# Thirty zero products of 256 columns in place of fifteen of 512, and three unread inputs laid out as one

**Trace summary.** The page is one execution under the profiler, slowest core; times in us unless marked ns, Lnnn a source line. Parts: engine busy times, 40 slices in busy tenths (PEclk is TensorE's granted clock), DMA queues, the critical chain, the costliest instruction groups (busy, mean ns, idle before and its releaser), DMA issues.

```text
span 103.1 us, 3123 instructions; the slowest of 8 cores (102.5 to 103.1 us)
## 1 busy us (share of the span) xinstructions
PE 98.1 (95%) x1223; PEld 80.2 (78%) x1223; DVE 75.0 (73%) x207; ACT 66.7 (65%) x129; POOL 47.6 (46%) x95
## 2 busy tenths in 40 slices
PE   5999989999999999989999999999999999999990
PEld 1359979999999856757677767565777999999990
DVE  1638968957677589999999897995805574866961
ACT  5197976792934252977577958969999942973100
POOL 6706474897397064285345541436084684200000
PEclk9999999999999999999999999999999999999999
DMA  2798998200000000000000000000000000000101
GB/s 53 122 208 273 349 159 189 57 6 0 0 6 3 0 6 3 0 0 6 0 6 0 6 0 0 6 0 3 6 0 0 0 6 0 0 0 0 51 0 51
DMA packets 2557, 4.07 MB, mean 40 GB/s; under 512 B 368, under 2 KB 1520, under 8 KB 2416
## 3 DMA queue, kind: packets, MB, share of 16 engines
q1 hardware_dynamic: 2544, 3.89, 15.8%
HBM read 3.63 MB, written 0.26 MB: 38 GB/s over the span
## 4 chain that ended last, share of the span: by engine, by line
PE 81%; DVE 13%; issue 2%; ACT 1%
PE ps L357 26%; PE ps L388 16%; PE ps L575 9%; PE ps L607 6%; PE ps L465 4%; PE ps L514 4%; DVE neg_max L1437 4%; PE ps L348 4%; DVE neg_max L1436 3%; PE ps L585 2%; DVE neg_max L1439 2%; PE ps L399 2%; PE ps L479 2%; PE ps L326 2%; PE ps L316 1%
## 5 line engine op out<-in xcount | busy, mean ns | idle before, releaser
L357 PE MATMUL ps<-xf_parts,up_parts 128*128 128x256 f32 x216 | 30.3, 290 | 0.0
L357 PEld LDWEIGHTS ps<-xf_parts,up_parts 128*128 128x128 f32 x216 | 27.2, 189 | 0.8 <-ACT probs_b L1118 0.6
L388 PE MATMUL ps<-c_downs,hid 128*128 128x128 f32 x144 | 17.9, 275 | 0.3 <-issue 0.3
L388 PEld LDWEIGHTS ps<-c_downs,hid 128*128 128x128 f32 x144 | 17.0, 192 | 0.6 <-issue 0.5
L1439 DVE TENSOR_REDUCE neg_max<-ps 128x2 f32<-128x768 f32 (+1 forms) x16 | 16.6, 1083 | 1.2 <-PE ps L479 1.2
L882 POOL TENSOR_TENSOR hid<-product,spread 128x512 f32<-128x512 f32 x10 | 12.8, 1284 | 8.5 <-DVE product L1360 4.0
L1118 ACT ACTIVATE probs_b<-ps 128x1024 f32<-128x1024 f32 (+1 forms) x16 | 14.1, 921 | 2.7 <-PE ps L514 2.6
L1360 DVE TENSOR_TENSOR product<-ps,act 128x512 f32<-128x512 f32 x16 | 10.8, 683 | 2.0 <-PE ps L357 2.0
L1084 ACT ACTIVATE act<-ps 128x512 f32<-128x512 f32 (+1 forms) x20 | 10.6, 559 | 1.7 <-PE ps L357 1.5
L465 PE MATMUL ps<-stacked 32*128 32x256 f32 (+1 forms) x96 | 9.8, 316 | 0.6 <-ACT stacked L1104 0.2
L465 PEld LDWEIGHTS ps<-stacked 32*128 32x128 f32 x96 | 6.2, 183 | 4.1 <-DVE neg_max L1439 1.4
(11 more groups left out here) (124 smaller groups left out, 172.2 us busy)
## 6 DMA issues: line engine op xcount, KB each, us to landing
c_rows<-in_rows SPq DMA_DIRECT2D x1, 1026.0 KB, 15.1
probs_b<-in_w_up SPq DMA_DIRECT2D x4, 256.0 KB, 5.9
c_late<-in_late SPq DMA_DIRECT2D x1, 512.0 KB, 12.3
c_downs<-in_downs SPq DMA_DIRECT2D x1, 320.0 KB, 9.3
x_all<-in_x SPq DMA_DIRECT2D x2, 128.0 KB, 4.9
c_downs<-in_downs SPq DMA_DIRECT2D x1, 256.0 KB, 10.5
probs_b<-in_w_up SPq DMA_DIRECT2D x1, 128.0 KB, 4.1
out<-x_all SPq DMA_DIRECT2D x1, 128.0 KB, 1.9
```

The lines of the kernel that those rows point to most:

```text
L357: last = mm(bank[:, i * HALF:(i + 1) * HALF], up_parts[a][:, ch, side, :], xf_parts[n][:, b, :], start=(e == 0), stop=(e == len(UP_TERMS) ...
L388: last = mm(out, hid[:, k % HID_SLOTS, j * HALF + i * P:j * HALF + (i + 1) * P], c["w_down"][:, UNITS[u][j], :], start=first, stop=(u == N ...
```

**Timings so far.**

| | us |
|---|---|
| time, median of 3 runs | 107.25 (106.67 to 107.63) |
| the profiled execution's own time | 105.81 |
| its span, slowest core (core 1) | 103.1 |
| spans of the 8 cores | 102.5 to 103.1 |
| TensorE busy | 98.1 (95% of the span) |
| VectorE, ScalarE, GpSimd busy | 75.0, 66.7, 47.6 |
| chain that ended last: TensorE | 81% of the span |
| chain that ended last: VectorE | 13% of the span |
| zero products (line 607), busy | 5.9 in 15 products |

**Reference program.**

```python
x = x + 0.5 * ffn(layernorm(x))
x = x + attention(layernorm(x))      # 16 heads of 8, causal, rotated queries and keys
x = x + 0.5 * ffn(layernorm(x))

def ffn(x):                          # x: tokens x 128
    scores = softmax(x @ Wg.T)       # 16 experts, the best 2 kept
    h = gated(einsum('td,edh->teh', x, W1))      # gated(u, g) = u * silu(g)
    z = einsum('te,teh,ehd->td', cw, h, W2)      # cw: kept scores, 0 elsewhere
    return z + gated(x @ Ws1) @ Ws2
```

**Change tried.** Each zero product of 512 columns becomes two of 256 columns, both into the first 256 columns of the same bank; the calls and their places stay. In the table of inputs, the three arrays `ident_bf`, `sel` and `mask_bf` are laid side by side as one input, for which no tile is set aside on the chip and no transfer is issued.

```diff
 PACKS = {"first": (F32, [("wg", NE), ("rank", HT * NE)]),
          "downs": (F32, [("w_down", NCH * D)]),
+         "selectors": (BF16, [("ident_bf", P), ("sel", NPAIR * P), ("mask_bf", P)]),
...
         for pack, (dt, parts) in PACKS.items():
+            if pack == "selectors":
+                continue
             packs[pack] = sb("c_" + pack, list(t[pack].shape), dt)
...
                 zeros = warm.bitcast(BF16)
-                for _ in range(count):
-                    mm(bank, zeros[:, 0:P], zeros, start=True, stop=True)
+                for half in range(2 * count):
+                    mm(bank[:, 0:HALF], zeros[:, 0:P], zeros[:, 0:HALF], start=True, stop=True)
```

**Predicted.** The prediction took TensorE's own queue to bound the start of the kernel. Added loads and starts, counted as 0.2 us, and the inputs, worth 0, on top of the time before gave 107.45 us, range 106.5 to 108.4 us.

**After the run.** Faster: a run takes 0.61% less time than it did.

The changed kernel took 105.6 us, median of 22 executions (105.1 to 108.07); the kernel before, run beside it on the same chips, took 106.7 us, median of 22 (105.6 to 116.23; the three in the table ahead of the prediction are among them). The ratio is 0.9939, with a 95% interval of 0.9912 to 0.9965: 0.6% faster, 0.65 us. The ratio leaves out executions far above their kernel's fastest, which is why it is nearer to 1 than the two medians are.

What follows compares the result with a forecast made beforehand.

Steps and rivals of the forecast that it cites:

- TensorE is never idle from 1.25 us on, so what the zero products take is on the path, with no slack.: At the start, the waits run through TensorE's queue; the zero products end about when xn is written, 5.86 us.
- Each of the thirty short products costs more than half a long one: Zero products at the start: 22 times 16 ns plus 8 times 8 ns, 0.4 us at most, 0.2 us counted.
- The price of 8 ns: Extra per 256-column product with its own load: 115 ns against 107 ns for half a long one.
- The inputs laid out as one are worth 0: Three inputs laid out as one: no transfer reads them before or after, so worth 0.
- The clock might rise later, or sooner, with the shorter products.: At the start: later adds 1.7 us, 109.3 us (slower by over 1%: 0.16); sooner saves up to 0.5 us (faster: 0.13).
- The time is the chain's change added to the time before.: Whole kernel: added loads and starts lengthen TensorE's chain at the start, 0.2 us counted, giving 107.45 us.
- the term for the loads: Fifteen added weight loads and starts among the zero products: 0.4 us at most, 0.2 us after later waits on VectorE.

**Why the prediction missed.**

The main cause of the gain is outside the changed products. Splitting them adds thirty instructions to TensorE's program, fifteen weight loads and fifteen products, and so its tenth and last instruction fetch of 16 KB starts at 96.7 to 97.7 us on every core, under the last products. Before, its place lay so near the end of the program (27 recorded instructions ahead of it, in place of 50 or more) that in the profiled execution the trace shows none on four cores, two had it at 98.6 and 98.7 us, and two only after the output was written, at 104.5 and 104.9 us; the execution's time, 105.81 us, is the landing of the latter (106.12 us less a constant 0.31, fitted here, that gives the profiled executions of three other programs of that length to 0.01 us). With thirty satisfied waits on TensorE in place of the split, products untouched, the kernel took 105.73 us, ratio 0.992 (0.9885 to 0.9956); with the split kept and thirty instructions dropped elsewhere in TensorE's program it took 106.96 us, ratio 0.9975 (0.992 to 1.003), and the late fetches were back. Executions with 2.3 us or more outside the longest span were 3 of 10 to 13 of 23 in each program of the old length that ran ten times or more, and none of 46 in the three longer programs.

The steps of the prediction:

- *TensorE is never idle from 1.25 us on, so what the zero products take is on the path, with no slack.* Half right. On core 1 of both kernels it is so. On three of eight cores after, TensorE waited 0.25 to 0.49 us for the normalised tile behind the zero products, and on one before 0.20 us.
- *Each of the thirty short products costs more than half a long one, by 16 ns at the lower clock (22 of them) and 8 ns at the higher (8), 0.4 us in all, of which 0.2 count.* Wrong in size, a term of the sum that was mis-sized: 22 products of 256 columns took 4.87 us where 11 of 512 took 4.87, and 8 took 1.04 us where 4 took 1.03. The cost is 0.00 and 0.01 us. The products start 213 to 214 ns apart in place of 426 to 427 at the lower clock, and 109 to 110 ns apart in place of 216 at the higher. The price of 8 ns came from products in the middle of the kernel with their own data; it was then doubled for the lower clock with no row behind the doubling. The Trainium skill, page "TensorE: Matmul & The Clock Gate", section "Wait — 56ns, not 53.3ns?", has matmuls back to back start N / 1.2 GHz apart at the lower clock and about 2.5 ns over N / 2.4 GHz at the higher. The first agrees with these distances, by which the split is free; the second gives, as an estimate, 4 × 2.5 = 10 ns for the four products more behind the transposes, and the trace has 0.01 us.
- *The inputs laid out as one are worth 0.* Right: with that alone 106.45 us, ratio 1.0004 (0.9952 to 1.0056).
- *The clock might rise later, or sooner, with the shorter products.* Neither shows. It rises at a moment that differs by core in both kernels: the first stretch of zero products took 4.25 to 4.87 us before and 4.05 to 4.88 us after. The granted clock reads 1.00 through all of it, though the products run at both levels, so it does not show this rise.
- *The time is the chain's change added to the time before.* This is the step that failed: the forecast of 0.2 us slower put the change of everything outside the chain at nothing, without a reason. The sum treated what lies between span and time as fixed; in the profiled executions it went from 2.7 to 2.1 us while the longest span went from 103.1 to 103.4. The profile and the times before had both numbers, 105.81 for the execution and 103.1 for its span, and the question why 2.7 us lay between them was not put. The thirty instructions were counted only as work at the start, not as thirty places by which everything behind them moves in the program.
- The forecast of 107.45 us was also 0.2 us above a median of three, 107.25; over 22 executions the kernel before has 106.7. Of the 1.85 us between forecast and result, 0.55 are this, 0.2 the term for the loads, and 1.1 the fetch, as the medians of all executions have it (106.7 to 105.6); by the ratio of 0.9939 the fetch is worth 0.65 us. So a part of the miss was bad luck in the three executions that the forecast started from.

What stays open: why the fetch, once its place is near the end, comes at 98.7 us on some cores and much later on others (101.6 to 106.0 us over all traces of that length), while on others the traces show none. Thirty instructions at the pace of the last products (32 loads and 32 products in 3.59 us, 0.112 us for two instructions) are 1.7 us, and 97.0 plus 1.7 is, as an estimate, 98.7, so the early cases are where they should be; what holds the later ones back no run shows. The gain by itself is also a matter of luck with the program's length: dropping thirty other instructions took it away. Only two lengths, thirty instructions apart, were run, so at which length it comes and goes isn't known.

**What to carry to other kernels.**

Before costing a small edit, look at the gap between an execution's time and its longest span, over several executions; if it varies while the span doesn't, look at the transfers behind the last instruction. Here thirty instructions near the start of TensorE's program changed them. When a change gains what its rows can't explain, test the instruction count by itself: put in as many idle instructions as the change adds, and take as many out of the change. And do not credit the visible edit with it: with the program's length held, the shorter products brought nothing that these runs can show.

**What was not expected of the hardware.**

- An instruction fetch can hold up data: the 16,384 bytes take 0.9 to 1.75 us in the eight traces. In one execution the output's last eighteen packets on the core concerned started at 104.28 us, at the end of a fetch from 102.85 to 104.29, and the core's span became 105.9 us in place of 103.5. In another, a fetch from 101.64 to 103.39 us did the same, and the span became 105.0 us.
- A fetch that the program seems no longer to need still holds up the end. The trace before shows no tenth fetch on four cores, and on cores 1 and 7 it started when the last recorded instruction of TensorE was over; where it landed last, at 106.12 us, the execution took until then.
- The Trainium skill, page "Runtime: NRT & Kernel Launch", section "Instruction fetch mechanics", says that instructions are fetched in blocks of 16 KiB, 256 instructions, by the sequencer's own queue while the current block runs, and that crossing a block is mostly hidden. The block's size agrees with the packets here. That it is hidden holds for the nine earlier fetches (in the traces before and after, TensorE is busy for 97% or more of the time of each, but for one of the 144), and not for one at the tail: there it cost 0.7 us in the profiled execution before (105.81 against 105.14 us by the span). The measurement decides.
- A wait on a semaphore long set costs TensorE's stream nothing that the trace shows: with thirty such instructions between the zero products, these still started 426 to 427 ns apart at the lower clock.
